# Opening of a graph convolution plus mixture-of-experts kernel: feature rows on one DMA queue, the first matrix piece on another

## The chip, the cores and the metric

The kernel runs on one core of one Trainium2 chip. The metric is the device time of one execution in microseconds (us). Engine names in the profile: PE is TensorE, DVE is VectorE, ACT is ScalarE, POOL is GpSimd, SP is SyncE, which only issues transfers. SP and ACT each own a hardware queue of transfers; the profile calls SP's q1 and ACT's q10.

## What is computed

With N = 10000 nodes, D = 128 and a 10000 x 10000 float32 matrix `adj`:

```python
def gnn(user_feat, item_feat, adj, W_item, b_item, W_user, b_user):
    h = item_feat @ W_item.T + b_item
    b = user_feat @ W_user.T + b_user
    return relu(adj @ h + b)

x = x + gnn(layernorm(x), item_feat, adj, W_item, b_item, W_user, b_user)
x = x + ffn(layernorm(x), Wr, br, ln_g, ln_b, W1, b1, W2, b2)   # 8 experts, top 2 of them, exact GELU
return x
```

## The kernel before

The program is one instruction stream per engine, written by hand, with semaphores between them. It has three stages. The **opening** computes `h` (10000 x 128) into `h_rows` in SBUF. The **adjacency stage** goes over `adj` in 20 chunks of 512 rows (`U`); each chunk is 6 pieces (`PIECES`) of 13 blocks (`KP`) per partition group, and accumulates `adj @ h` in PSUM. The **expert stage** works on 47 tiles of 512 slots, and a last part adds the results.

**Opening.** `item_feat` is read as 78 blocks (`KT`) of 128 rows, with block t's rows spread over four groups (`NG`) of 32 partitions; every transfer of features, and of `adj`, writes to one such group `g` only (partitions 32g to 32g+31). `FEAT_PARTS` cuts the 78 blocks into parts, each with its own semaphore and four transfers, one per group. The blocks go through PE and ACT in 20 groups of four (`NQ`): PE turns four blocks (L794), ACT copies them from PSUM (L560), PE multiplies by the turned `W_item` (L802), DVE adds the bias into `h_rows` (L942). A small set of constants (`small`, L462) is loaded for later.

**Adjacency.** A piece is loaded in two halves, slots s of `nat` (four slots, so two pieces), each half as four transfers (groups 0 to 3) of 32 partitions x 8 x 416 values, which is 416 KB; a whole piece is eight transfers, 3.41 MB. DVE turns 32 x 32 squares of it into `adjT` (L986; for the first piece of all, L952, one block at a time between the bias additions of the opening). PE then runs 8 blocks in float32 (L815) and 5 blocks as three products each of split operands (L823, L825, L828). The split is made by ACT (`adj_high`, L590) and POOL (`adj_rest`, L696). SP's queue brings groups 0 and 1, ACT's queue groups 2 and 3.

**What orders the start of the adjacency stage.** In chunk 0, piece 0, DVE first waits for `x_loaded`, the load of the chunk's rows of `x` into `xin`, and takes its statistics (L962, L968). Only then does it turn piece 1 (L986) and normalise `x` (L974). POOL's program for piece 0 begins with `rstd(0, k)`, which waits for those statistics, ahead of `h_rest` and `adj_rest` (L683, L685, L692, L696). PE transposes the normalised `x` (L410) after the products of piece 0 and before those of piece 1, so piece 1 can't start before L974 has ended. On SP the load of `x` is issued in `step` at i = 1, behind SP's share of pieces 0 and 1; `rem_nat` follows it, then piece 2.

On ACT, before, `load_features(act, range(NG), (2,))` issues the third part of the features (46 blocks x 4 groups), then `load_adj` for two of four groups of piece 0, all ahead of the first copy of the loop over q (L560).

Of the kernel before, what the change touches and what calls it, by code (L numbers as in the profile page):

```python
# [37 lines left out]
BLK = 32  # L38
# [4 lines left out]
def graph_moe_kernel(nc, x, adj, item_feat, W_item, b_item, W_user, b_user,  # L43
# [4 lines left out]
    NG = P // BLK  # L48
    KT = N // P
    GI = KT * BLK  # L50
# [3 lines left out]
    KP = KT // PIECES  # L54
    J = KP * BLK
    U = 512
# [6 lines left out]
    HR = R // 2  # L63
# [1 line left out]
    WHOLE = KP - SPLIT  # L65
    TS = 2
    SMALL = 7
    FEAT_PARTS = [(0, 8), (8, 32), (32, KT)]
    assert D == P and GI * NG == KT * P and KP * PIECES == KT and 2 * PIECES % NAT == 0 and PIECES % TS == 0

    K = 2
# [15 lines left out]
    with ExitStack() as ctx:  # L87
# [15 lines left out]
        nat = sb("nat", [P, NAT, HR, J])  # L103
# [17 lines left out]
        rows = sb("rows", [P, 2, U // P, K, ROW])  # L121
# [107 lines left out]
        nat_loaded = [sem(f"nat_loaded{s}") for s in range(NAT)]  # L229
# [156 lines left out]
        def load_adj(eng, k, i, ranges):  # L386

            rows = k.rows(adj)
            for s, n, _, a, b in halves(k, i):
                after(eng, adj_turned, k.c * (2 * PIECES) + (n - NAT))  # L390
                for g in ranges:
                    eng.dma_start(nat[g * BLK:(g + 1) * BLK, s, 0:b - a, :],
                                  rows[a * BLK:b * BLK, g * GI + i * J:g * GI + (i + 1) * J]
                                  .rearrange("(r a) j -> a r j", a=BLK)).then_inc(nat_loaded[s], 16)

        def load_features(eng, ranges, parts):

            for n in parts:
                a, b = FEAT_PARTS[n]
                for g in ranges:  # L400
                    eng.dma_start(h_rows[g * BLK:(g + 1) * BLK, a:b, :],  # L401
                                  item_feat[g * GI + a * BLK:g * GI + b * BLK, :].rearrange("(k j) f -> j k f", j=BLK)
                                  ).then_inc(feat_loaded[n], 16)
            if NG - 1 in ranges and len(FEAT_PARTS) - 1 in parts:
                eng.dma_start(h_rows[0:BLK, KT, :], item_feat[REM0:N, :]).then_inc(feat_loaded[-1], 16)
# [42 lines left out]
        def _(sp):  # L448

            for dst, src in [(wi_nat, W_item), (wu_nat, W_user),  # L450
                             (bi_rows[:], b_item.rearrange("(a d) -> a d", a=1).broadcast_to([P, D]))]:
                sp.dma_start(dst, src).then_inc(first_loaded, 16)
            load_features(sp, (0, 1), (0,))
            load_features(sp, range(NG), (1,))
            sp.wait_ge(par_zero, 1)
            small = [(br_rows[:], br.rearrange("(a d) -> a d", a=1).broadcast_to([P, E])),
                     (bu_col[:], b_user.rearrange("(d a) -> d a", a=1)), (wr_sb[:], Wr),
# [2 lines left out]
            assert len(small) == SMALL  # L460
            for dst, src in small:
                sp.dma_start(dst, src).then_inc(consts_loaded, 16)  # L462

            def step(k):
                k2 = k.back(2)
                if k.fixed and k.c == CH:

                    sp.wait_ge(adj_turned, CH * (2 * PIECES))
                    sp.dma_start(w1_raw, W1.rearrange("e d h -> d e h")).then_inc(w1_loaded, 16)
                    for e in range(E):  # L470
                        sp.dma_start(w2_raw[:, e, :].rearrange("p (c d) -> p c d", c=HC), W2[e, :, :].rearrange("(c p) d -> p c d", p=P)
                                     ).then_inc(w2_loaded, 16)
                for i in range(PIECES):
                    if k.there:
                        load_adj(sp, k, i, (0, 1))
                    if i == 1 and k.there:
                        after(sp, x1_ready, k.c - 1)
                        xr = k.rows(x)
                        move_rows(sp, k, lambda t, t0, m: xin[0:m, k.s, t, :], lambda t, t0, m: xr[t0:t0 + m, :],
                                  (xin[:, k.s, :, :], xr.rearrange("(t p) d -> p t d", p=P) if not k.last else None),  # L480
                                  x_loaded[k.s], 16)
                        after(sp, rem_turned, k.c)
                        sp.dma_start(rem_nat[:, 0:k.n // BLK, :],
                                     k.rows(adj)[:, REM0:N].rearrange("(r a) j -> a r j", a=BLK)
                                     ).then_inc(rem_loaded, 16)
                    if i == 2 and k2.there:
                        sp.wait_ge(x1_ready, k2.c + 1)
                        o = k2.rows(x1_dram)
                        move_rows(sp, k2, lambda t, t0, m: o[t0 + (0 if t else SKIP):t0 + m, :],
                                  lambda t, t0, m: x1[(0 if t else SKIP):m, k2.s, t, :],  # L490
                                  (o.rearrange("(t p) d -> p t d", p=P) if not k2.last else None, x1[:, k2.s, :, :]),
                                  x1_stored[k2.s], 16)
# [51 lines left out]

        @block.scalar
        def _(act):
            load_features(act, (2, 3), (0,))
            act.wait_ge(wT_psum, 2)
            act.activation(wiT[:], ps_x[:, 0:D], ACT.Copy).then_inc(wT_ready, 1)
            act.activation(wuT[:], ps_x[:, D:2 * D], ACT.Copy).then_inc(wT_ready, 1)  # L550
            load_features(act, range(NG), (2,))
            load_adj(act, At(0, 0, 0), 0, (2, 3))
            for q in range(NQ):
                if q == 6:
                    load_adj(act, At(0, 0, 0), 1, (2, 3))

                act.wait_ge(feat_turned, q + 1)
                after(act, h_psum, q - 1)
                w = P * len(item_groups[q]) - (P - BLK) * (q == NQ - 1)
                act.activation(featT[:, q % 2, 0:w], bank[4 + q % 2][:, 0:w], ACT.Copy).then_inc(featT_ready, 1)  # L560
# [370 lines left out]
        def _(dve):  # L931
            dve.wait_ge(first_loaded, 16 * 3)
            for q in range(NQ):

                dve.wait_ge(h_psum, q + 1)
                for n, t in enumerate(item_groups[q]):
                    if t == KT:
                        dve.tensor_tensor(h_rows[0:BLK, t, :], bank[6 + q % 2][0:BLK, n * P:(n + 1) * P],
                                          bi_rows[0:BLK, :], ALU.add).then_inc(h_ready, 1)
                full = [t for t in item_groups[q] if t < KT]  # L940
                w = len(full)
                ins = dve.tensor_tensor(h_rows[:, full[0]:full[0] + w, :],  # L942
                                        bank[6 + q % 2][:, 0:w * P].rearrange("p (k d) -> p k d", d=D),
                                        bi_rows[:].unsqueeze(1).to_broadcast([P, w, D]), ALU.add)
                ins.then_inc(h_ready, 1)
                if q >= NQ - KP:

                    j = q - (NQ - KP)
                    if j == 0:
                        dve.wait_ge(nat_loaded[0], 16 * NG)  # L950
                        dve.wait_ge(nat_loaded[1], 16 * NG)
                    ins = dve.transpose(adjT[:, 0, j, :], nat[:, 0:2, :, :].rearrange("p s r j -> p (s r) j")  # L952
                                        [:, :, j * BLK:(j + 1) * BLK])
# [322 lines left out]
```

## Time and profile before

| | us |
|---|---|
| median of 3 runs | 1809.58 |
| the three runs | 1800.19, 1811.41, 1809.58 |
| the profiled execution | 1797.68, of it span 1795.9 |
| opening: until the first product of the adjacency stage | 69.35 |
| adjacency stage | from there to about 1400 |

The profile is one execution, and starts are counted from the start of its span. A row of the timeline gives start, duration, engine, line, operation, and output<-input; "x4" means four of them merged in one row, and brackets show the idle time before it and what ended it. ACTq and SPq rows are the issuing of transfers, not the transfers themselves.

### The profile page before, as it was taken

What the parts mean: (1) busy time and instruction counts of PE and PEld (TensorE: products, weight loads), DVE (VectorE), ACT (ScalarE), POOL (GpSimd) and SP (SyncE); (2) the same over time, 40 slices, a digit from 0 to 9 for tenths busy, and PEclk for the clock granted to TensorE, in tenths of its full rate; (3) what the DMA queues carried; (4) which work ended last, traced back from release to release, by engine and by line L of the source; (5) the groups of instructions that cost most, each with busy time, mean ns of one, the idle gap of its engine ahead of it and who ended that gap; (6) DMA issues with size and microseconds to landing.
All of it is one profiled execution on the core that took longest, in us unless ns stands there. A gap on an engine that the chain in (4) does not pass through costs nothing.

```text
span 1795.9 us, 23813 instructions
## 1 busy us (share of the span) xinstructions
PE 1663.3 (93%) x6278; PEld 1056.1 (59%) x6278; DVE 1525.3 (85%) x2512; ACT 600.0 (33%) x549; POOL 1228.4 (68%) x1115
## 2 busy tenths in 40 slices
PE   1999999999999999999999999999997599999970
PEld 1755555555555555555555555555566478888850
DVE  0968898998998998998998998998997678888855
ACT  0422222222222222222222222222222288888850
POOL 0376668678678678678678678678677547777870
PEclk9999999999999999999999999999999599999995
DMA  9799999999999999999999999999977632222218
GB/s 224 211 326 322 331 304 340 305 316 346 298 323 351 299 318 347 315 311 335 321 312 334 326 311 334 324 312 328 325 241 213 160 108 82 82 82 81 82 58 348
DMA packets 346625, 479.90 MB, mean 267 GB/s; under 512 B 34040, under 2 KB 337744, under 8 KB 345808
## 3 DMA queue, kind: packets, MB, share of 16 engines
q1 hardware_dynamic: 198080, 247.04, 46.4%
q10 hardware_dynamic: 137424, 209.51, 36.2%
q0 software_dynamic: 11072, 22.76, 3.7%
q8 instruction: 23, 0.38, 0.1%
q14 instruction: 26, 0.21, 0.0%
HBM read 443.84 MB, written 35.37 MB: 267 GB/s over the span
## 4 chain that ended last, share of the span: by engine, by line
PE 43%; DVE 24%; issue 13%; POOL 13%; DMA 4%; ACTq 2%; SPq 1%; DVEq 0%; ACT 0%; POOLq 0%
PE bank L815 25%; DVE adjT L986 13%; POOL y_slots L767 10%; PE bank L828 4%; PE bank L823 4%; PE bank L825 4%; DVE xn L974 4%; DMA y_far<-y_slots 2%; POOL expert_regions L705 2%; DVE rows L1039 1%; DVE ln_stats L962 1%; ACTq L401 1%; PE bank L802 1%; POOL adj_rest L696 1%; PE bank L410 1%
## 5 line engine op out<-in xcount | busy, mean ns | idle before, releaser
L986 DVE STREAM_TRANSPOSE adjT<-nat 128x3328 f32<-128x3328 f32 x238 | 834.3, 3543 | 87.4 <-PE bank L828 87.4
L696 POOL TENSOR_TENSOR adj_rest<-adjT,adj_high 128x512 fp32r<-128x512 f32 (+1 forms) x600 | 732.8, 1254 | 214.2 <-ACT adj_high L590 214.1
L815 PE MATMUL bank<-adjT,h_rows 128*128 128x512 f32 (+1 forms) x1920 | 831.0, 586 | 1.8 <-DVE h_rows L957 1.8
L815 PEld LDWEIGHTS bank<-adjT,h_rows 128*128 128x128 f32 x1920 | 359.0, 190 | 414.7 <-issue 403.4
L590 ACT ACTIVATE adj_high<-adjT 128x2560 fp32r<-128x2560 f32 (+1 forms) x120 | 274.9, 2291 | 795.7 <-PE bank L828 795.7
L767 POOL DMA_INDIRECT y_slots<-spare,place_now x188 | 231.3, 1231 | 103.1 <-issue 65.0
L823 PE MATMUL bank<-adj_high,h_high 128*128 128x512 f32 (+1 forms) x600 | 278.7, 465 | 0.0
L828 PE MATMUL bank<-adj_rest,h_high 128*128 128x512 f32 (+1 forms) x600 | 234.1, 390 | 2.5 <-POOL adj_rest L696 1.4
L825 PE MATMUL bank<-adj_high,h_rest 128*128 128x512 f32 (+1 forms) x600 | 231.3, 386 | 0.0
L705 POOL DMA_INDIRECT expert_regions<-rows,dest x158 | 159.0, 1006 | 41.2 <-issue 39.9
L825 PEld LDWEIGHTS bank<-adj_high,h_rest 128*128 128x128 f32 x600 | 112.9, 188 | 46.5 <-issue 27.3
L823 PEld LDWEIGHTS bank<-adj_high,h_high 128*128 128x128 f32 x600 | 112.9, 188 | 46.2 <-issue 27.3
L907 PE MATMUL bank<-x_hi,w1s 128*128 128x512 f32 x376 | 130.9, 409 | 2.9 <-DVE x_lo L1201 2.9
L828 PEld LDWEIGHTS bank<-adj_rest,h_high 128*128 128x128 f32 x600 | 112.6, 188 | 31.5 <-POOL adj_rest L696 8.5
L626 ACT ACTIVATE nat<-bank,b1s 128x512 f32<-128x512 f32 x188 | 128.8, 689 | 1.3 <-PE bank L907 0.6
L919 PE MATMUL bank<-h_hi,w2s 128*128 128x512 f32 x376 | 120.8, 402 | 2.0 <-DVE h_lo L1219 2.0
L683 POOL TENSOR_TENSOR ln_var_eps<-ln_mean_var,eps 128x4 f32<-128x4 f32 (+1 forms) x60 | 12.4, 207 | 154.1 <-DVE ln_mean_var L968 153.4
L1219 DVE TENSOR_TENSOR h_lo<-nat,h_hi 128x2048 fp32r<-128x2048 f32 x47 | 107.3, 2282 | 2.9 <-ACT h_hi L632 2.9
L632 ACT ACTIVATE h_hi<-nat 128x2048 fp32r<-128x2048 f32 x47 | 90.1, 1917 | 0.0
L580 ACT ACTIVATE gT<-bank,bu_col 128x512 f32<-128x512 f32 (+1 forms) x20 | 13.6, 678 | 210.1 <-PE bank L878 210.1
L907 PEld LDWEIGHTS bank<-x_hi,w1s 128*128 128x128 f32 x376 | 71.8, 191 | 18.6 <-DVE x_lo L1201 3.5
L919 PEld LDWEIGHTS bank<-h_hi,w2s 128*128 128x128 f32 x376 | 67.2, 189 | 14.2 <-issue 2.2
(151 smaller groups left out, 1462.6 us busy)
## 6 DMA issues: line engine op xcount, KB each, us to landing
nat<-in_adj SPq DMA_DIRECT2D x468, 416.0 KB, 7.9
nat<-in_adj ACTq DMA_DIRECT2D x468, 416.0 KB, 8.2
spare<-expert_regions SPq DMA_DIRECT2D x47, 260.0 KB, 2.9
y_near<-y_slots SPq DMA_DIRECT2D x3, 1792.0 KB, 10.2
xin<-in_x SPq DMA_DIRECT2D x19, 256.0 KB, 9.6
x_kept<-x SPq DMA_DIRECT2D x19, 256.0 KB, 10.6
y_slots<-spare,place_now POOLq DMA_INDIRECT x188, 2.3
h_rows<-in_L_gnn_item_feat ACTq DMA_DIRECT2D x4, 736.0 KB, 24.4
```

Source lines behind the costliest of these rows:

```text
L590: act.activation(adj_high[:, :, 0:k.n], adjT[:, i % TS, WHOLE:KP, 0:k.n], ACT.Copy).then_inc(adj_high_ready, 1)
L626: act.activation(h_full[:, k.s, m, :], bank[m][:], ACT.Gelu, bias=b1s[:, k.s, m:m + 1]).then_inc(gelu_ready, 1)
L696: pool.tensor_tensor(adj_rest[:, i % TS, WHOLE + j, 0:k.n], adjT[:, i % TS, WHOLE + j, 0:k.n], adj_high[:, j, 0:k.n].bitcast(F32), ALU.sub ...
L705: pool.indirect_dma_start(out=region_dram, out_offset=bass.IndirectOffsetOnAxis(ap=dest[0:m, k.s, n * 4 + t:n * 4 + t + 1], axis=0), in_=r ...
L767: pool.indirect_dma_start(out=y_slots, out_offset=bass.IndirectOffsetOnAxis(ap=place_now[:, k.s, t:t + 1], axis=0), in_=y_rows[:, k.s, t, ...
L815: pe.matmul(acc[k.s][:, 0:k.n], h_rows[:, i * KP + j, :], adjT[:, i % TS, j, 0:k.n], start=(i == 0 and j == 0), stop=False)
L823: pe.matmul(acc[k.s][:, 0:k.n], h_high[:, i, j, :], adj_high[:, j, 0:k.n], start=False, stop=False)
L825: pe.matmul(acc[k.s][:, 0:k.n], h_rest[:, at, :], adj_high[:, j, 0:k.n], start=False, stop=False)
L828: ins = pe.matmul(acc[k.s][:, 0:k.n], h_high[:, i, j, :], adj_rest[:, i % TS, WHOLE + j, 0:k.n], start=False, stop=False)
L907: ins = pe.matmul(bank[m][:], w1s[:, k.s, w, m * P:(m + 1) * P], xp[:, k.s, :], start=(n == 0), stop=(n == 2))
L919: ins = pe.matmul(bank[5][:], w2s[:, b.s, w, m * D:(m + 1) * D], hp[:, b.s, m, :], start=(m == 0 and n == 0), stop=(m == HC - 1 and n == 2))
L986: dve.transpose(adjT[:, i % TS, :, a * BLK:b * BLK].rearrange("p k (r a) -> p r k a", a=BLK), nat[:, s, 0:b - a, :].rearrange("p r (k j) - ...
```

## The change

SP now issues all of `item_feat`, in six parts (8, 16, 16, 16, 12 and 10 blocks), each of four transfers. Part 0 comes first, then the seven small constants, then the other parts. Behind them stand all eight transfers of piece 1 of chunk 0, then `x`, `rem_nat` and piece 2 (groups 0 and 1) as before. ACT issues no features. It issues piece 0 of chunk 0 with all four groups: three transfers at its start and one each ahead of the copies q = 1, 3, 5, 7 and 9. On DVE the one-block turns of piece 0 stand behind groups 9 to 18, one each, and the last three behind group 19; before they stood behind groups 7 to 19, one each.

```diff
-    FEAT_PARTS = [(0, 8), (8, 32), (32, KT)]
+    FEAT_PARTS = [(0, 8), (8, 24), (24, 40), (40, 56), (56, 68), (68, KT)]
+    FIRST_TURN = 9
...
+        def load_first(eng, parts):
+
+            rows = adj[0:U, :]
+            for s, g in parts:
+                eng.dma_start(nat[g * BLK:(g + 1) * BLK, s, :, :],
+                              rows[s * HR * BLK:(s + 1) * HR * BLK, g * GI:g * GI + J]
+                              .rearrange("(r a) j -> a r j", a=BLK)).then_inc(nat_loaded[s], 16)
...
-            load_features(sp, (0, 1), (0,))
-            load_features(sp, range(NG), (1,))
+            load_features(sp, range(NG), (0,))
             sp.wait_ge(par_zero, 1)
...
             for dst, src in small:
                 sp.dma_start(dst, src).then_inc(consts_loaded, 16)
+            load_features(sp, range(NG), range(1, len(FEAT_PARTS)))
 
             def step(k):
                 k2 = k.back(2)
+                starting = k.fixed and k.c == 0
...
                 for i in range(PIECES):
-                    if k.there:
-                        load_adj(sp, k, i, (0, 1))
+                    if k.there and not (starting and i == 0):
+                        load_adj(sp, k, i, range(NG) if starting and i == 1 else (0, 1))
...
         def _(act):
-            load_features(act, (2, 3), (0,))
+            first_parts = [(s, g) for s in range(2) for g in range(NG)]
+            load_first(act, first_parts[0:3])
             act.wait_ge(wT_psum, 2)
...
-            load_features(act, range(NG), (2,))
-            load_adj(act, At(0, 0, 0), 0, (2, 3))
             for q in range(NQ):
-                if q == 6:
-                    load_adj(act, At(0, 0, 0), 1, (2, 3))
+                if q % 2 == 1 and q < 10:
+                    load_first(act, first_parts[3 + q // 2:4 + q // 2])
...
-                if q >= NQ - KP:
-
-                    j = q - (NQ - KP)
+                turns = range(q - FIRST_TURN, KP if q == NQ - 1 else q - FIRST_TURN + 1) if q >= FIRST_TURN else ()
+                for j in turns:
                     if j == 0:
                         dve.wait_ge(nat_loaded[0], 16 * NG)
                         dve.wait_ge(nat_loaded[1], 16 * NG)
```

ACT's program from its start to the copies of the groups (`adjT<-bank`, since the copied features share space with `adjT`). Before:

```order
L401 DMA h_rows<-in_L_gnn_item_feat 32x8x128 x2
L549 ACT_TABLE_LOAD
L549 ACTIVATE wiT<-bank 128x128
L550 ACTIVATE wuT<-bank 128x128
L401 DMA h_rows<-in_L_gnn_item_feat 32x46x128 x4
L405 DMA h_rows<-in_L_gnn_item_feat 32x128
L392 DMA nat<-in_adj 32x8x416 x4
L560 ACTIVATE adjT<-bank 128x512 x6
L392 DMA nat<-in_adj 32x8x416 x4
L560 ACTIVATE adjT<-bank 128x512 x13
```

The same place now:

```order
L401 DMA nat<-in_adj 32x8x416 x3
L560 ACT_TABLE_LOAD
L560 ACTIVATE wiT<-bank 128x128
L561 ACTIVATE wuT<-bank 128x128
L569 ACTIVATE adjT<-bank 128x512
L401 DMA nat<-in_adj 32x8x416
L569 ACTIVATE adjT<-bank 128x512 x2
L401 DMA nat<-in_adj 32x8x416
L569 ACTIVATE adjT<-bank 128x512 x2
```

The first copy stood behind nine large transfers and now stands behind none but the three at the start; three more pairs of copies with one transfer ahead follow.

SP's program from the first features to the load of `x` (`xin<-in_x`) and behind it. Before:

```order
L401 DMA h_rows<-in_L_gnn_item_feat 32x8x128 x2
L401 DMA h_rows<-in_L_gnn_item_feat 32x24x128 x4
L462 DMA br_rows<-in_L_ffn_br 128x8
...
L462 DMA adjT<-in_L_ffn_b 8x128
L392 DMA nat<-in_adj 32x8x416 x8
L423 DMA xin<-in_x 128x4x128
L483 DMA rem_nat<-in_adj 32x16x32
L392 DMA nat<-in_adj 32x8x416 x24
```

The same place now:

```order
L410 DMA h_rows<-in_L_gnn_item_feat 32x8x128 x4
L470 DMA br_rows<-in_L_ffn_br 128x8
...
L470 DMA adjT<-in_L_ffn_b 8x128
L410 DMA h_rows<-in_L_gnn_item_feat 32x16x128 x12
L410 DMA h_rows<-in_L_gnn_item_feat 32x12x128 x4
L410 DMA h_rows<-in_L_gnn_item_feat 32x10x128 x4
L414 DMA h_rows<-in_L_gnn_item_feat 32x128
L393 DMA nat<-in_adj 32x8x416 x8
L432 DMA xin<-in_x 128x4x128
L493 DMA rem_nat<-in_adj 32x16x32
L393 DMA nat<-in_adj 32x8x416 x24
```

Ahead of `x` stood 32 blocks of features (part 0 only for groups 0 and 1) and eight transfers of `adj`; now all 78 blocks for all groups and eight transfers of `adj` (piece 1 alone, all groups).

DVE's program at the end of the opening, now:

```order
L947 TENSOR_TENSOR h_rows<-bank,bi_rows 32x128
L951 TENSOR_TENSOR h_rows<-bank,bi_rows 128x256
L960 STREAM_TRANSPOSE adjT<-nat 128x512 x3
L965 MEMSET h_rows 16x128
L970 BN_STATS ln_stats<-xin 128x6 x4
L976 BN_AGGR ln_mean_var<-ln_stats 128x2 x4
L994 STREAM_TRANSPOSE adjT<-nat 128x8x13x32 x2
L982 TENSOR_SCALAR xn<-xin,ln_mean_var,ln_rstd 128x128 x4
```

Before, the third of these rows was a single turn. The statistics of `x` (L970, L962 before) stand ahead of the turning of piece 1 in both.

## Rows read from the trace of the kernel before

**Rows 1.** The page: span, and busy time of four engines.

```profile
span 1795.9 us, 23813 instructions
...
PE 1663.3 (93%) x6278; PEld 1056.1 (59%) x6278; DVE 1525.3 (85%) x2512; ACT 600.0 (33%) x549; POOL 1228.4 (68%) x1115
```

**Rows 2.** Waits to 1400 us, TensorE: total us, times, longest.

```profile
PE bank L802 <- ACT adjT L560: 30.8, 1, 30.8
PE bank L777 <- DMA bi_rows<-in_L_gnn_b_item: 5.4, 1, 5.4
```

**Rows 3.** Timeline of the opening: start, duration, engine, line, operation.

```profile
0.78 0.39 SPq L452 DMA_DIRECT2D adjT<-in_L_gnn_W_item  x1
...
6.46 20.32 ACTq L401 DMA_DIRECT2D h_rows<-in_L_gnn_item_feat  x3
...
19.93 2.58 SPq L423 DMA_DIRECT2D xin<-in_x  x1
...
26.81 8.61 ACTq L405 DMA_DIRECT2D h_rows<-in_L_gnn_item_feat  x1
35.45 3.36 ACTq L392 DMA_DIRECT2D nat<-in_adj  x4
38.85 1.09 ACT L560 ACTIVATE adjT<-bank 128x512 f32<-128x512 f32 x2 [32.30 <-issue]
...
60.94 0.47 PEld L794 LDWEIGHTS bank<-ident,h_rows 128*128 128x128 f32 x4
...
62.27 0.47 PEld L794 LDWEIGHTS bank<-ident,h_rows 128*128 128x128 f32 x4
...
68.14 0.40 DVE L942 TENSOR_TENSOR h_rows<-bank,bi_rows 128x256 f32<-128x256 f32 x1
68.47 0.68 DVE L952 STREAM_TRANSPOSE adjT<-nat 128x512 f32<-128x512 f32 x1
```

**Rows 4.** Timeline, first pieces of the adjacency stage.

```profile
69.22 0.80 DVE L962 BATCH_NORM_STATS2 ln_stats<-xin 128x6 f32<-128x128 f32 x4
...
69.35 8.83 PE L815 MATMUL bank<-adjT,h_rows 128*128 128x512 f32 x16 [1.77 <-DVE h_rows L957]
...
70.46 7.14 DVE L986 STREAM_TRANSPOSE adjT<-nat 128x3328 f32<-128x3328 f32 x2
...
70.70 0.20 POOL L683 TENSOR_TENSOR ln_var_eps<-ln_mean_var,eps 128x4 f32<-128x4 f32 x1 [67.27 <-DVE ln_mean_var L968]
...
74.74 6.24 POOL L696 TENSOR_TENSOR adj_rest<-adjT,adj_high 128x512 fp32r<-128x512 f32 x5 [1.19 <-ACT adj_high L590]
...
77.53 5.04 DVE L974 TENSOR_SCALAR xn<-xin,ln_mean_var,ln_rstd 128x128 f32<-128x128 f32 x4
...
82.62 0.66 PE L410 MATMUL bank<-ident,xn 128*128 128x128 f32 x4 [1.01 <-DVE xn L974]
...
83.11 7.03 PE L815 MATMUL bank<-adjT,h_rows 128*128 128x512 f32 x16
```

**Rows 5.** Transfers, 5 to 10 us: packets, MB, rate; features alone, SP's queue.

```profile
DMA packets 2042, 1.02 MB, mean 205 GB/s; under 512 B 42, under 2 KB 2042, under 8 KB 2042
```

**Rows 6.** Transfers, 20 to 25 us: both queues, share of 16 engines.

```profile
q1 hardware_dynamic: 494, 0.79, 83.2%
q10 hardware_dynamic: 491, 0.25, 28.5%
```

**Rows 7.** Transfers, 30 to 35 us, the same columns.

```profile
q1 hardware_dynamic: 664, 1.05, 82.8%
q10 hardware_dynamic: 657, 0.34, 29.4%
```

**Rows 8.** Transfers, 50 to 55 us: `adj` on ACT's queue alone.

```profile
DMA packets 667, 1.04 MB, mean 208 GB/s; under 512 B 42, under 2 KB 667, under 8 KB 667
```

**Rows 9.** Transfers, 85 to 95 us: `adj` on both queues.

```profile
q1 hardware_dynamic: 1141, 1.79, 54.9%
q10 hardware_dynamic: 1119, 1.75, 51.7%
```

**Rows 10.** All transfers: count, KB of each, us from issue to landing.

```profile
adjT<-in_L_gnn_W_item SPq DMA_DIRECT2D x1, 64.0 KB, 2.4
```

**Rows 11.** Transfers, 10 to 15 us: features on both queues.

```profile
DMA packets 2407, 1.22 MB, mean 243 GB/s; under 512 B 33, under 2 KB 2407, under 8 KB 2407
```

## The prediction

> **What bounds the kernel now.** I read the page first, then the waits, then the timeline of the first 90 us, then the transfers in windows of 5 us.
>
> TensorE is busy 93% of a span of 1795.9 us [rows 1]. Up to 1400 us it has one large wait: 30.8 us, once, for ACT's copy L560; the next one, for the first constants, is 5.4 [rows 2]. The timeline shows why. From 6.46 us ACT stands at the issue of the large feature transfers (three of them take 20.32 us, the short L405 8.61, the four of `adj` 3.36), and its first copy comes at 38.85 [rows 3]. From there one group takes 62.27 - 60.94 = 1.33 us, so 20 groups take 27 us, and the last turn of piece 0 ends at 68.47 + 0.68 = 69.15 [rows 3]. The adjacency stage starts at 69.35 [rows 4]. Behind it PE is all but full, so what the opening saves reaches the end, if nothing else is late at its end.
>
> What can be late is x. Three engines hang on its load: DVE's statistics start at 69.22, POOL's first step waits for them until 70.70 and only then makes `adj_rest` (its 5 steps end at 74.74 + 6.24 = 80.98), and DVE turns piece 1 behind them and normalises x until 77.53 + 5.04 = 82.57; PE passes L410 at 82.62 and begins piece 1 at 83.11 [rows 4]. In other words, piece 1 begins 13.9 us after the start of the statistics, however early piece 0 was turned. Before, x was issued at 19.93 [rows 3] and long there.
>
> **The change, part by part.**
>
> *ACT's stall.* It goes. The first copy no longer stands behind nine issues. By itself this is worth up to about 31 us [rows 2], until the features arrive too late.
>
> *Prices of packets.* The windows give what a packet occupies. Features have packets of 512 B, `adj` of 1664 B (416 values). A feature packet alone: 5 us / 2042 = 2.45 ns [rows 5]. An `adj` packet alone: 5 us / 667 = 7.5 ns [rows 8]. Where both queues have work they take turns packet by packet: 494 against 491, and 664 against 657 [rows 6, 7]. A pair of one of each then takes 5 us / 492 = 10.2 ns, or 5 us / 660 = 7.6 ns. In the first window both queues write into partitions 0 to 63 (SP groups 0 and 1 of `adj`, ACT group 1 of the features), in the second ACT writes group 2. So an `adj` packet beside features adds 7.7 or 5.1 ns; in the changed kernel the groups meet in all combinations, and I take the middle, 6.4. A pair of two `adj` packets takes 10 us / 1130 = 8.8 ns where SP's goes to the lower half and ACT's to the upper [rows 9]; where both go to the same half I take twice the price of one, 15 ns, since rows 6 show no gain there (2.45 + 7.5 = 10).
>
> *When the features are in.* SP's queue holds 384 packets of weights and bias, 78 x 128 + 32 = 10016 of features and about 440 small ones: 10840 x 2.45 ns = 26.6 us. ACT's eight transfers of piece 0 are 2048 packets, all asked for before the last parts are through: 2048 x 6.4 ns = 13.1 us. The first transfer, 128 packets or 0.3 us of data, was issued at 0.78 [rows 3] and landed 2.4 us later [rows 10]; I split the other 2 us evenly, 1 us ahead of the data and 1 us behind. So the queue starts at 1.8: 1.8 + 26.6 + 13.1 = 41.5 us. Bounds: 38.8 with 5.1 ns, 44.2 with 7.7. Two queues of features did 2407 packets in 5 us [rows 11], 2.08 ns each; that advantage of before is given up.
>
> *End of the opening.* The last part has three groups. From the turning of group 17 (62.27) to the last bias addition (68.54) it was 6.3 us [rows 3]; then three turns of 0.68 us come instead of one. So piece 0 is turned at 41.5 + 1 + 6.3 + 2.1 = 50.9 us, against 69.15: 18 us earlier. The five issues between ACT's copies cost 0.3 to 1 us each here, covered by the wait for features.
>
> *When x is in.* Piece 1, 2048 packets, starts on SP's queue at 41.5. It is alone until ACT, at 50.9, asks for groups 2 and 3 of piece 2, which flow from about 52. By then 10.5 us / 7.5 ns = 1400 packets are through. The next 136 go to group 1: 136 x 8.8 = 1.2 us. The last 512 go to groups 2 and 3, where ACT's go: 512 x 15 = 7.7 us. That is 60.9. The 512 packets of x meet ACT's last 376: 376 x 8.9 (between 7.6 and 10.2) = 3.3 us, and 0.3 for the rest: 64.6, landed at 65.6.
>
> *What that leaves.* The statistics start at 65.6 instead of 69.22: 3.6 us gained. ACT's `adj_high` is ready long before, so POOL's 1.19 us wait for it [rows 4] goes; DVE's normalising, at 1.26 us each, runs beside POOL's work and may follow it. Between 0 and 1.2, I take 0.6. The PE gap in piece 0 (its first eight blocks end near 60, the split ones wait for POOL until about 70) costs nothing, since PE waits for L974 anyway: at most 8.83 - 7.03 = 1.8 us [rows 4], if the first products of piece 1 run at the lower clock. Piece 2's groups 0 and 1 follow x on SP's queue: 512 short packets (1.3 us) and 1024 x 7.5 = 7.7 us, landed at about 75; DVE asks for them at 65.6 + 13.3 = 79. That is hidden by 4 us. From piece 1 on the order is that of before.
>
> **Sum.** 1797.7 - 3.6 - 0.6 = 1793.5 us for an execution like the profiled one. That one is the fastest of the four on record; their mean is 1804.7 and the median of three 1809.58. I place the forecast at the mean, 1804.7 - 4.2 = 1800.5.
>
> **The rivals.**
>
> *The queue doesn't matter (8 in 100).* If two queues' rates held for one, features at 243 GB/s [rows 11] and `adj` at 354 (3.54 MB in 10 us [rows 9]), the 5.4 MB of weights and features and 6.8 MB of two pieces would take 22 and 19 us; x would land at 44, the turns end near 43, and 25 us would be gained: 1772 by the profiled execution. Against it stand 205 and 208 GB/s for a queue alone [rows 5, 8]. The Trainium skill (DMA: Bandwidth & Descriptors, "Issuing engines are not separate DMA queues") says that issuing on several engines only saves issue time; by it this rival would hold, and rows 5, 8 and 9 speak against it.
>
> *Less contention (12 in 100).* If piece 1 stays alone to its end, it is through at 41.5 + 15.4 = 56.9, x at 58.2, landed at 59.2: 10 us gained, 1787.
>
> *x just as late as DVE was (12 in 100).* With 7.7 ns per packet everything is 2.7 us later, x at 68.3, and the lower clock costs 1.8: no change, 1797.
>
> *ACT stalls again, slower (8 in 100).* ACT's queue filled before: three issues took 20.32 us and the short L405 8.6 [rows 3]. If the five issues between the copies wait for a place each time, the groups go at that pace. Five short ones of 2.6 us, as SP's load of x took [rows 3], make 13 us and stay within the 18. From 18 us in total on the opening ends later than 69: at 5 x 8.6 = 43 us it would be 25 us later, 1823. For it: the wait for a queue is what this trace shows. Against: ACT's queue then held 5888 packets, now 256 at a time behind the first 768.
>
> **How the numbers follow.** The forecast has 60 in 100: 1 to 9 us gained. About 1% (18 us) is what a measurement of this kernel can tell from no change. Faster by over 1% needs the first rival: 0.08. Slower by over 1% needs the last one in its heavy form: 0.03. The rest, 0.89, is within. The range takes 11 us of gain off the fastest execution, 1787, and 2 us of loss on the median, 1812; it leaves out the first and the last rival.
>
> **What would show it.** In the changed profile: L569 (the copy, L560 before) starts near 10 us and runs at intervals of the features; SP alone moves 205 GB/s where ACT asks for nothing; the features are in at 39 to 44; the last one-block turn (L960) ends near 51; DVE waits for x, 10 us and more, at L970; PE has a gap in piece 0 before its split products, and begins piece 1 near 79. The prediction is wrong if DVE doesn't wait for x, or if piece 1 begins before 70 or after 84.

## The result and the profile after

The changed kernel takes 1797.64 us (median of 4 runs, 1791.84 to 1801.08) against 1809.82 of the kernel before in the same comparison (1800.19 to 1811.41). The ratio is 0.9936, with a 95% interval of 0.991 to 0.9962: faster by 0.64%, less than the 1% named in the prediction. In the profiled executions the span went from 1795.9 to 1790.1 us.

The page, with the lines that answer to [rows 1]:

```profile
span 1790.1 us, 23828 instructions
...
PE 1668.9 (93%) x6278; PEld 1059.1 (59%) x6278; DVE 1525.4 (85%) x2512; ACT 598.5 (33%) x549; POOL 1233.3 (69%) x1115
```

The shares tell nothing, since the change is in the first 85 us of 1790. The waits do. TensorE's up to 1400 us, with the same columns as [rows 2]:

```profile
PE bank L868 <- DVE mask L1090: 12.6, 2, 7.9
PE bank L803 <- DMA h_rows<-in_L_gnn_item_feat: 10.7, 3, 5.9
PE bank L786 <- DMA bi_rows<-in_L_gnn_b_item: 8.3, 1, 8.3
PE bank L419 <- DVE xn L982: 5.2, 2, 3.9
```

The wait of 30.8 us for ACT's copy is gone. In its place PE waits for features three times (L803 is L794 of before), at most 5.9 us. DVE has a wait of its own, up to 100 us:

```profile
DVE ln_stats L970 <- DMA xin<-in_x: 5.5, 1, 5.5
```

The timeline of the opening, to be read beside [rows 3]:

```profile
8.28 29.89 SPq L410 DMA_DIRECT2D h_rows<-in_L_gnn_item_feat  x20
...
28.96 0.69 DVE L951 TENSOR_TENSOR h_rows<-bank,bi_rows 128x512 f32<-128x512 f32 x1 [0.64 <-PE bank L811]
...
36.12 1.11 PE L803 MATMUL bank<-ident,h_rows 128*128 128x128 f32 x4 [5.87 <-DMA h_rows<-in_L_gnn_item_feat]
...
37.03 1.91 PE L811 MATMUL bank<-wiT,adjT 128*128 128x128 f32 x8
38.21 0.84 SPq L414 DMA_DIRECT2D h_rows<-in_L_gnn_item_feat  x1
...
39.10 5.25 SPq L393 DMA_DIRECT2D nat<-in_adj  x8
...
44.39 1.97 SPq L432 DMA_DIRECT2D xin<-in_x  x1
...
54.22 1.86 DVE L960 STREAM_TRANSPOSE adjT<-nat 128x512 f32<-128x512 f32 x3
```

ACT's first copy comes at 13.44 us instead of 38.85, and its copies now go on as soon as there are features. The longest wait, 5.87 us, is that of group q = 10, which needs the fourth part of the features. The opening ends at 54.22 + 1.86 = 56.1 us instead of 69.15. The issue of x moved from 19.93 to 44.39. What follows, beside [rows 4]:

```profile
56.28 10.04 PE L824 MATMUL bank<-adjT,h_rows 128*128 128x512 f32 x16 [2.95 <-DVE h_rows L965]
...
61.74 0.87 DVE L970 BATCH_NORM_STATS2 ln_stats<-xin 128x6 f32<-128x128 f32 x4 [5.51 <-DMA xin<-in_x]
...
63.05 7.14 DVE L994 STREAM_TRANSPOSE adjT<-nat 128x3328 f32<-128x3328 f32 x2
...
63.29 0.20 POOL L692 TENSOR_TENSOR ln_var_eps<-ln_mean_var,eps 128x4 f32<-128x4 f32 x1 [59.85 <-DVE ln_mean_var L976]
...
66.09 6.25 POOL L705 TENSOR_TENSOR adj_rest<-adjT,adj_high 128x512 fp32r<-128x512 f32 x5
...
70.11 4.08 DVE L982 TENSOR_SCALAR xn<-xin,ln_mean_var,ln_rstd 128x128 f32<-128x128 f32 x4
...
74.24 0.66 PE L419 MATMUL bank<-ident,xn 128*128 128x128 f32 x4 [1.34 <-DVE xn L982]
...
74.74 7.03 PE L824 MATMUL bank<-adjT,h_rows 128*128 128x512 f32 x16
```

Piece 0 starts 13.1 us earlier (56.28 against 69.35), the statistics of x 7.5 us earlier (61.74 against 69.22), and piece 1 8.4 us earlier (74.74 against 83.11). Of the 13 us about 5 are lost to the load of x (DVE waits 5.51 for it). The 8.4 us are kept. The last product of a chunk (L878 before, L887 after; its first and last start stand in the row, for chunks 0 and 19) comes in the kernel before at

```profile
L878 PE MATMUL bank<-rem_T,h_rows x40: 401/588/692, 135.5 to 1381.8; 32*128 32x512 f32 x38, 32*128 32x288 f32 x2
```

and in the changed one at

```profile
L887 PE MATMUL bank<-rem_T,h_rows x40: 401/588/692, 127.1 to 1373.8; 32*128 32x512 f32 x38, 32*128 32x288 f32 x2
```

The end of chunk 0 (the first start in this row) holds the opening and the first chunk and nothing behind them, so it is used below beside the timed runs. Each such number comes from one profiled execution. The opening alone ended at 69.35 and 69.64 us in the two profiles of the kernel before, and chunk 0 at 135.5 and 135.8.

### The profile page after: what moved, and what is told of

Same layout as the page of the kernel before. It is cut to its first block, busy times and chain, and to the rows that moved or that the text cites. A ratio compares the mean times of both kernels' runs of the same rounds, so it can differ in the third digit from the quotient of the medians.

```text
span 1790.1 us, 23828 instructions
## 1 busy us (share of the span) xinstructions
PE 1668.9 (93%) x6278; PEld 1059.1 (59%) x6278; DVE 1525.4 (85%) x2512; ACT 598.5 (33%) x549; POOL 1233.3 (69%) x1115
## 4 chain that ended last, share of the span: by engine, by line
PE 63%; DVE 15%; issue 7%; POOL 7%; DMA 4%; SPq 3%; DVEq 0%; ACT 0%; POOLq 0%; ACTq 0%
PE bank L824 31%; DVE adjT L994 8%; PE bank L928 6%; PE bank L916 6%; PE bank L837 5%; PE bank L832 5%; PE bank L834 5%; POOL y_slots L776 2%; DVE xn L982 2%; POOL adj_rest L705 2%; PE bank L419 2%; SPq L410 2%; DMA y_far<-y_slots 2%; POOL expert_regions L714 2%; PE bank L425 1%
## 5 line engine op out<-in xcount | busy, mean ns | idle before, releaser
L776 POOL DMA_INDIRECT y_slots<-spare,place_now x188 | 236.0, 1255 | 100.8 <-issue 60.7
```

What stands on the lines that cost most here:

```text
L776: pool.indirect_dma_start(out=y_slots, out_offset=bass.IndirectOffsetOnAxis(ap=place_now[:, k.s, t:t + 1], axis=0), in_=y_rows[:, k.s, t, ...
```

## The experiments

**Theory A**: in chunk 0 everything hangs on the load of x; piece 1 starts 13 us after it, and the end of the kernel moves with it. **Rivals**: the earlier opening is what gains, and x has slack (D); piece 1, now on one queue, is as late as x (C); a part of the gain comes from elsewhere (B).

### The changed kernel again

No edit.

> The changed kernel itself, timed more often, beside the others. In its profile the opening ended at 56.3 us instead of 69.35, x landed at 61.7 and piece 1 began at 74.7 instead of 83.1. Theory A (everything in chunk 0 hangs on the load of x, and the end of the kernel moves with it): 8 us below before, ratio 0.9955 with about 0.2% of scatter. Theory B (the median difference of 12 us is real and half of it comes from elsewhere): ratio 0.993.

1792.34 us against 1805.44, ratio 0.9925 (0.9908 to 0.9942): 13.1 us. The opening is as in the first profile: DVE waits 6.6 us for x, and chunk 0 ends at 128.0, 7.5 us before that of the kernel before. The timed difference is 5.6 us larger than that. The ratio is the one that B named. But the three runs that follow were compared with the same runs of the kernel before, and there too the timed difference is 4 to 5.5 us larger than that of the trace, also where the change's gain is gone. So these microseconds are no property of this change.

### x ahead of piece 1

```diff
                 for i in range(PIECES):
-                    if k.there and not (starting and i == 0):
-                        load_adj(sp, k, i, range(NG) if starting and i == 1 else (0, 1))
-                    if i == 1 and k.there:
+                    if k.there and i == (0 if starting else 1):
                         after(sp, x1_ready, k.c - 1)
                         xr = k.rows(x)
...
+                    if k.there and not (starting and i == 0):
+                        load_adj(sp, k, i, range(NG) if starting and i == 1 else (0, 1))
+                    if i == 1 and k.there:
```

(In later chunks x also changes place with SyncE's share of piece 1.)

> The changed kernel with the load of x ahead of piece 1 on SyncE's queue instead of behind it. Theory A: x lands near 43 us, DVE no longer waits for it and starts its statistics at 56.3, when the opening ends, and piece 1 begins near 69.5 instead of 74.7: 5 us faster than the changed kernel. Rival C (piece 1 itself is as late as x, since it now comes through one queue at 213 GB/s): its second half lands near 58.5 and is asked for at 61, so at most 1 us is lost; if C held, piece 1 would begin near 74 again and the gain be 0 to 1 us.

Measured: 1787.98 us, ratio 0.99 (0.9882 to 0.9918), 4.4 us under the changed kernel of the same comparison. DVE's row of the timeline has no wait any more:

```profile
56.94 0.80 DVE L971 BATCH_NORM_STATS2 ln_stats<-xin 128x6 f32<-128x128 f32 x4
...
58.17 7.14 DVE L995 STREAM_TRANSPOSE adjT<-nat 128x3328 f32<-128x3328 f32 x2
```

The statistics start right behind the opening, and the turning of piece 1 doesn't wait for its data either, so C falls. TensorE reaches piece 1 at 70.85. Chunk 0 ends at

```profile
L888 PE MATMUL bank<-rem_T,h_rows x40: 401/588/692, 123.3 to 1374.8; 32*128 32x512 f32 x38, 32*128 32x288 f32 x2
```

4.7 us before the changed kernel of the same comparison (128.0). Both measures agree with A's 5. The timed runs alone would be a weak proof: the two intervals, 0.9882 to 0.9918 and 0.9908 to 0.9942, overlap a little. The trace and the next run carry the argument.

### x behind piece 2

```diff
-                    if i == 1 and k.there:
+                    if k.there and i == (2 if starting else 1):
                         after(sp, x1_ready, k.c - 1)
                         xr = k.rows(x)
...
+                    if i == 1 and k.there:
                         after(sp, rem_turned, k.c)
```

(In chunk 0 x now stands behind `load_adj` of i = 2. `rem_nat` keeps its place at i = 1, and so it too goes ahead of x there.)

> The changed kernel with the load of x behind SyncE's four transfers of piece 2 in chunk 0. The opening is untouched and still ends near 56. Theory A: x lands 8 to 9 us later, near 70, and piece 1 begins near 83: the whole gain over the kernel before is lost (ratio 1.000). Rival D (the gain is that of the earlier opening, the load of x has slack): no difference to the changed kernel.

Measured: 1803.56 us, ratio 0.999 (0.9977 to 1.0002), 11.2 us slower than the changed kernel of the same comparison. The opening is the same (it ends at 55.9), and DVE stands 16 us:

```profile
71.88 0.87 DVE L971 BATCH_NORM_STATS2 ln_stats<-xin 128x6 f32<-128x128 f32 x4 [15.95 <-DMA xin<-in_x]
```

Chunk 0 ends at 139.0, 11.0 us later than in the changed kernel. Against the kernel before the trace shows 3.5 us more, the timed runs 1.9 less: the whole gain of the change is lost by the place of one load of 256 KB. D falls, A stands.

### The matrix's first piece later on ACT's queue

```diff
-    FIRST_TURN = 9
+    FIRST_TURN = 12
...
-                if q % 2 == 1 and q < 10:
-                    load_first(act, first_parts[3 + q // 2:4 + q // 2])
+                if 7 <= q < 12:
+                    load_first(act, first_parts[q - 4:q - 3])
```

> The changed kernel with five of ACT's transfers of piece 0 ahead of the copies q = 7 to 11 instead of 1, 3, 5, 7 and 9, and the one-block turns from group 12 on instead of 9. Features meet fewer matrix packets, so PE no longer waits near 31 to 37 us for the fourth part of the features and the opening ends near 50 instead of 56. The packets on SyncE's queue ahead of x are the same, but ACT's piece 2 is asked for earlier and competes with piece 1. Theory A: x lands at 62 to 65, so nothing is gained or 0 to 3 us are lost, although the opening is 6 us shorter. Rival D: 6 us faster than the changed kernel.

Measured: 1794.74 us, ratio 0.9936 (0.9917 to 0.9955). That is 2.4 us more than the changed kernel, which the intervals can't tell from nothing. The fourth part of the features did come in time: from 17.57 us on, PE ran the groups from q = 2 without a gap to q = 13 at 32.3, and then waited only 2.1 us, for the fifth part. But the opening didn't end at 50 as expected; DVE waited for the piece:

```profile
DVE adjT L960 <- DMA nat<-in_adj: 8.6, 1, 8.6
DVE ln_stats L970 <- DMA xin<-in_x: 3.7, 1, 3.7
```

It ended at 58. Each of the two orders tried left one of the two loads late: the features (waited for until 36.1) or the piece (until 43.1). The load of x came at 61.90, as in the changed kernel (61.74): the packets ahead of it on SyncE's queue are the same. Chunk 0 ended at 128.9. Since the opening was not shortened, this run doesn't decide between A and D; the two runs that move x do.

### Two queues for the features

The second question was what a queue costs. **Theory Q**: a queue alone, writing to 32 partitions at a time, moves about 210 GB/s; two with opposite halves of the partitions move more. **Rival E**: the queues share one rate.

```diff
-    FIRST_TURN = 9
+    FIRST_TURN = 14
...
-            load_features(sp, range(NG), (0,))
+            load_features(sp, (0, 1), (0,))
...
-            load_features(sp, range(NG), range(1, len(FEAT_PARTS)))
+            load_features(sp, (0, 1), range(1, len(FEAT_PARTS)))
...
-                    if k.there and not (starting and i == 0):
-                        load_adj(sp, k, i, range(NG) if starting and i == 1 else (0, 1))
+                    if k.there:
+                        load_adj(sp, k, i, (0, 1))
...
-            load_first(act, first_parts[0:3])
+            load_features(act, (2, 3), (0, 1))
...
-                if q % 2 == 1 and q < 10:
-                    load_first(act, first_parts[3 + q // 2:4 + q // 2])
+                if q < 8:
+                    load_features(act, (2 + q % 2,), (2 + q // 2,))
+                elif q < 16:
+                    i, s, g = (q - 8) // 4, (q - 8) // 2 % 2, 2 + q % 2
+                    act.dma_start(nat[g * BLK:(g + 1) * BLK, 2 * i + s, :, :], ...)
```

(Against the version with x ahead of piece 1, whose place for x it keeps.)

> A version meant to beat both: the six parts of the features go on both queues at once (SyncE groups 0 and 1, ScalarE groups 2 and 3, one transfer between two copies, two parts ahead of the first), pieces 0 and 1 are shared by the queues as in the kernel before, x stands right behind the features on SyncE's queue, and the one-block turns begin with group 14. Theory Q (a queue alone that writes to 32 partitions is limited to about 210 GB/s, two with opposite halves are not): the features flow at 280 to 290 GB/s and are in near 21 us, pieces 0 and 1 at 340 to 350, in near 42; PE goes through the groups without a wait, the opening ends near 44, x is there by then and piece 1 begins near 58: chunk 0 ends 24 us earlier than before, ratio 0.984 to 0.987. Rival E (the queues share one rate, issuing on two saves issue time only): everything moves at 210 to 230 GB/s as in the changed kernel, 12 MB take 53 us, the opening ends near 50 or later and piece 1 begins past 66.

Measured: 1785.77 us against 1803.14, ratio 0.9897 (0.9882 to 0.9913). The opening ended at 54.4 instead of 44, and chunk 0 at 120.2, 15.3 us earlier than in the kernel before, not 24. The transfers show which part of the expectation failed. From 10 to 15 us:

```profile
DMA packets 2174, 1.08 MB, mean 216 GB/s; under 512 B 66, under 2 KB 2174, under 8 KB 2174
...
q1 hardware_dynamic: 1648, 0.82, 94.1%
q10 hardware_dynamic: 526, 0.26, 26.7%
```

From 20 to 25 us:

```profile
DMA packets 2757, 1.38 MB, mean 276 GB/s; under 512 B 96, under 2 KB 2757, under 8 KB 2757
...
q1 hardware_dynamic: 1369, 0.70, 60.7%
q10 hardware_dynamic: 1388, 0.69, 60.4%
```

From 10 to 15 us ACT's queue had little to move, 526 of 2174 packets, and the rate was near that of one queue. Where both had work all the time, from 20 to 25 us, it was 276 GB/s, and 349 to 385 from 30 to 40 us for the matrix. A queue quite alone moved 215 GB/s, from 20 to 25 us of the version with piece 0 later:

```profile
DMA packets 2166, 1.07 MB, mean 215 GB/s; under 512 B 70, under 2 KB 2166, under 8 KB 2166
...
q1 hardware_dynamic: 2166, 1.07, 121.9%
```

So E falls. But ACT's queue ran dry early, since ACT issues between copies and the copies waited for features. Its share of the features took until near 30 us, not 21, and the piece was in at 41.5, where DVE had waited 5.5 us.

What do the two queues give beyond the place of x, which this version shares with the one before? In the trace chunk 0 ends at 120.2 against 123.3, 3.1 us earlier. The timed ratios, 0.9897 and 0.99, show no difference.

### Both queues on the same half

```diff
-            load_features(sp, (0, 1), (0,))
+            load_features(sp, (0, 2), (0,))
...
-            load_features(act, (2, 3), (0, 1))
+            load_features(act, (1, 3), (0, 1))
```

(Against the version with the features on both queues, and the same in its later parts.)

> The version with the features on both queues, with one edit: SyncE brings groups 0 and 2, ScalarE groups 1 and 3, so that at a time both queues write features to partitions 0 to 63 or both to 64 to 127. In the version before it, with groups 0 and 1 against 2 and 3, features on both queues moved at 276 GB/s (20 to 25 us), a queue alone at 216. Theory Q in its form by halves (what limits a queue alone is the half of the partitions, not the queue): two queues on the same half move no more than one, 205 to 220 GB/s, the features are in 4 to 6 us later and chunk 0 ends later by up to that. Rival G (the limit is one of the queue): 270 to 280 GB/s again and no difference in the end.

From 20 to 25 us, with both queues at work:

```profile
DMA packets 2357, 1.16 MB, mean 232 GB/s; under 512 B 88, under 2 KB 2357, under 8 KB 2357
```

232 GB/s against 276. The expectation's 216 for a queue alone is from a window in which ScalarE's queue moved 526 of 2174 packets; a queue really alone moved 205 to 228 with these packets (205 from 10 to 15 and 228 from 36 to 41 us in the changed kernel, 215 above). So two queues on one half are near the rate of one. What is left of an advantage may come from times when they were out of step and met in opposite halves; the trace doesn't show which half a packet went to. Chunk 0 ended at 122.0, 1.8 us later, less than the 4 to 6 expected for the features. DVE waited for the piece behind them in both versions (5.3 and 5.5 us). Timed, this version had 1782.87 us against 1798.31, ratio 0.9911 (0.9891 to 0.9932), which can't be told from the one before it. The rates speak for it that what limits a queue alone is in large part the half of the partitions it writes to. [Rows 6] and [rows 7] say the same: there the two queues' sum was 207 GB/s (1.04 MB in 5 us) with both in the lower half and 278 (1.39 MB) with one in each.

### The kernel before without ACT's stall

```diff
-    FEAT_PARTS = [(0, 8), (8, 32), (32, KT)]
+    FEAT_PARTS = [(0, 8), (8, 32), (32, 44), (44, 56), (56, 68), (68, KT)]
+    FIRST_TURN = 12
...
-            load_features(act, range(NG), (2,))
-            load_adj(act, At(0, 0, 0), 0, (2, 3))
             for q in range(NQ):
-                if q == 6:
-                    load_adj(act, At(0, 0, 0), 1, (2, 3))
+                if q in (0, 2, 4, 6):
+                    load_features(act, range(NG), (2 + q // 2,))
+                if q in (8, 12):
+                    load_adj(act, At(0, 0, 0), (q - 8) // 4, (2, 3))
```

> The kernel before with ACT's stall alone taken away: SyncE's program stays that of before, ACT issues the last 46 blocks of features in four parts ahead of the copies q = 0, 2, 4 and 6, and its shares of pieces 0 and 1 ahead of q = 8 and q = 12; the one-block turns begin with group 12. Theory Q: without moving the features to one queue, more is gained than by the change, since two queues carry the features and x stays early on SyncE's queue: the opening ends near 48, piece 1 begins near 62, chunk 0 ends about 20 us earlier than before, ratio 0.987 to 0.990. Rival F (ACT's queue stalls again at every issue between copies): the groups go at the pace of the issues, the opening ends near 60 and the gain is at most 9 us.

Measured: 1799.09 us, ratio 0.9979 (0.9968 to 0.9989), 4.0 us under the kernel before, where Q had asked for 20, and 2.1 in the trace (chunk 0 ends at 133.4). Rival F was right here:

```profile
ACT adjT L561 <- issue: 16.1, 2, 12.1
```

Four transfers of 320 packets and one of 32 ahead of the copy of q = 6, with others still queued, held it up by 12.1 us; four of 384 ahead of that of q = 4 did so by 4.0. F's 60 for the end of the opening was still too early: it ended at 67.0, since PE also waited 5.0 us for features and DVE 2.8 for piece 0. In the changed kernel, with one transfer of 256 packets ahead of every second copy, each of the five issues takes 0.32 to 0.35 us. So taking the large issues away from before the first copy isn't enough; it matters too how much of them stands between the copies. What in the changed kernel does it, the smaller transfers, the larger distance or the emptier queue, wasn't tried one by one.

### The kernel before again

> The kernel before, profiled again beside the others. In timed runs it was 13 us slower than the changed one, in the profiles only 6, and 7.5 to 8.4 at the end of chunk 0. If chip or execution make the difference, its profile here again ends chunk 0 at 136 to 137 us (first ReLU of the accumulator), with a span of 1796 to 1800. If something in its opening is slower in other executions, that may show as a later end of chunk 0, up to 5 us.

1802.33 us, the same as the kernel before in its comparison (0.9992, 0.9979 to 1.0006). Its opening is that of the profile shown, its adjacency stage isn't:

```profile
L878 PE MATMUL bank<-rem_T,h_rows x40: 401/588/692, 135.8 to 1387.5; 32*128 32x512 f32 x38, 32*128 32x288 f32 x2
```

From chunk 0 to chunk 19 it takes 1251.7 us here and 1246.3 in the profile shown. The same program differs by 5.4 us in a stage that the change doesn't touch, and the profile on which the prediction rested was the quicker of the two. In the eleven profiles of this document this stretch takes 1246.1 to 1252.8 us, so no difference between kernels in it goes beyond what one kernel shows by itself.

### Both queues, filled sooner

```diff
-    FIRST_TURN = 14
+    FIRST_TURN = 13
...
-            load_features(act, (2, 3), (0, 1))
+            load_features(act, (2, 3), (0, 1, 2))
...
-                if q < 8:
-                    load_features(act, (2 + q % 2,), (2 + q // 2,))
-                elif q < 16:
+                if q < 6:
+                    load_features(act, (2 + q % 2,), (3 + q // 2,))
+                elif q < 14:
```

(Against the version with two parts ahead of the first copy; the indices of the pieces behind move with q.)

> The version with the features on both queues, with ScalarE's share of the first three parts ahead of its first copy instead of two, everything behind it on its queue two groups earlier, and the one-block turns from group 13 on instead of 14. In the version before it ScalarE's queue had run dry at 5 to 15 us (1342 packets against 3498), and the piece's last transfer landed at 41.5, where DVE waited 5.5 us. Theory Q: both queues are busy from the start, the piece is in near 36, the opening ends at 47 to 50 instead of 54.4, and chunk 0 ends 19 to 22 us earlier than in the kernel before: ratio 0.986 to 0.988. If DVE still waits for the piece at 41, nothing changes.

Measured: 1782.58 us against 1798.31, ratio 0.9913 (0.9896 to 0.9929). The opening ended at 52.6 and chunk 0 at 119.0, 16.5 us before the kernel before and 1.2 before the version with two parts. DVE's wait for the piece fell from 5.5 to 3.6 us. The expected 19 to 22 us weren't reached: from 20 to 25 us SyncE's queue did 1524 packets and ACT's 607, at 209 GB/s, so ACT's queue ran short again, only later. Both versions on two queues beat the changed kernel in the trace by 7 to 9 us at the end of chunk 0. But 4.7 of these belong to the place of x. Against the version with x first and one queue for the features they are 3.1 and 4.3 us earlier in the trace, and no faster in the timed runs (0.9897 and 0.9913 against 0.99).

### All runs together

"Timed" is the median less that of the kernel before in the same comparison, "trace" the end of chunk 0 less 135.5.

| kernel | timed, us | trace, us |
|---|---|---|
| changed, first comparison | -12.2 | -8.4 |
| changed again | -13.1 | -7.5 |
| x ahead of piece 1 | -17.5 | -12.2 |
| x behind piece 2 | -1.9 | +3.5 |
| piece 0 later | -10.7 | -6.6 |
| two queues | -17.4 | -15.3 |
| stall alone | -4.0 | -2.1 |
| kernel before again | -0.8 | +0.3 |
| same half | -15.4 | -13.5 |
| two queues, sooner | -15.7 | -16.5 |

The four kernels of the second comparison, "changed again" to "piece 0 later", stand 4.1 to 5.6 us lower timed than in the trace, "two queues" and "stall alone" 2.1 and 1.9, the last two 1.9 lower and 0.8 higher. In the second and third comparison the kernels keep their order and, to within 1.5 us, their distances. In the last one they don't: 3.0 us apart in the trace, 0.3 timed. So a few microseconds between two kernels are shown only where both columns have them. The kernel before had medians of 1809.82, 1805.44, 1803.14 and 1798.31 in the four comparisons, and the offsets of the last three fall roughly with it, but that of the first, 3.8, doesn't fit that order. Since a kernel before that is itself slow or quick moves all its neighbours alike, the offset is hardly an effect of the opening. What in the adjacency or expert stage makes it differ between comparisons wasn't tried and stays open.

## Why the prediction was right or wrong

The total held: 1797.64 us lies in the range of 1787 to 1812 and 2.9 us from the forecast of 1800.5; within 1% was given 0.89. The mechanism held too: the stall goes and x is waited for in its place. Two of the steps below missed, and that the total came so near is in part luck (see the sum). Of the steps:

- **The stall goes, and the load of x takes its place.** Right. The two experiments that move x alone moved the end by -4.4 and +11.2 us.
- **Packet prices.** Right. A queue alone was taken at 205 to 208 GB/s and did 205 from 10 to 15 us and 214 from 45 to 50 (228 from 36 to 41).
- **"Piece 0 is turned at 50.9 us"** failed: it was 56.1. The step took it that the features' last part would be the one waited for, with three groups behind it. PE waited instead for the fourth part, until 36.12 us (5.87 of waiting), with the ten groups q = 10 to 19 still to come. The packets ahead explain it: of the 2487 from 25 to 35 us 958 were ACT's. The prediction's own prices give this wait too. Up to the end of the fourth part SyncE's queue has 384 + 440 + 7168 = 7992 packets, and ACT's 2048 all go before it: 1.8 + 19.6 + 13.1 + 1 = 35.5 us. The prices weren't wrong; the question which part is waited for wasn't asked. From there seven groups of 1.33 us lead to q = 17, at 44.8 instead of 42.5. The rest of the delay is TensorE's clock, which the step left out:

```profile
36.00:42.00 6.00, 5.88 (x29) 5.88 (x30) 1.77 (x3) 1.19 (x2) 0.00 (x0) 0.53 1.23 227
```

This is the window from 36 to 42 us: busy time of the five engines, then the granted clock, the share of the DMA engines and GB/s. The third number from the end, 0.53, says that most of the window ran at the lower level of 1.2 GHz, after PE had stood for 5.87 us. The seven groups took 12.0 us (q = 10 began at 36.12, q = 17 at 48.14) instead of 9.3. So of the 5.2 us by which the step missed, 2.3 are the part that it didn't look at, 0.6 the later end of that part, and 2.7 the clock; the end of the opening, 0.5 shorter than forecast, gave some back.
- **Contention of piece 1 with ACT's piece 2** failed, in the main as a consequence. The prediction let ACT ask at 50.9, which made x late by 6.4 us (65.6 against the 59.2 of the rival with less contention). ACT asked at 56.1, and up to 60 us its queue moved 3 packets. x was issued at 44.39 and landed 17.3 later, at 61.7: between the forecast and that rival. So DVE waited 5.5 us, not "10 us and more".
- **The chain behind x.** Predicted 13.4 less 0.6 from the start of the statistics to L419; it was 74.24 - 61.74 = 12.5. POOL's wait for ACT of 1.19 us went, as said. TensorE's granted clock was 0.50 from 56 to 62 us (the lower level, 1.2 GHz, after a wait of 2.95 us), and the first eight blocks took 10.04 us instead of 8.83. Here this cost nothing, because PE had to wait for L982.
- **Sum.** 4.2 us were forecast for chunk 0, 8.4 came. The term that was too small is the start of the statistics, 3.6 us forecast and 7.5 measured. The rest of the timed 12.2 us isn't in chunk 0. The change was forecast as 4.2 us and measured as 12.2, so the nearness of 1797.64 to 1800.5 comes from where the forecast was placed, at the mean of four executions, 7 us above the profiled one and 5 below the median of the comparison. That part is luck. The profiled execution of the changed kernel, at 1791.84, was 1.7 us under the 1793.5 of the sum.
- **The rivals.** "The queue doesn't matter" fell with the rates of 205 to 228 against 276 GB/s. "Less contention" came half true, as said. "x just as late" fell: the statistics started 7.5 us earlier. The ACT stall of the last rival didn't come in the changed kernel, but it did where four transfers stood ahead of a copy.

## What to carry to other kernels

When a queue is refilled, ask of every load behind the moved ones who stands and waits for it: here 256 KB of x, issued behind 3.4 MB that nobody needed so soon, took back 5 us, and one exchange of two loads returned them. When several parts of a load are waited for in turn, work out the arrival of each, not of the last alone. Loads that write to a quarter of the partitions each move faster on two queues with opposite halves (276 against 205 to 228 GB/s); here that was worth 3 to 4 us in the trace and nothing that the timed runs could tell. An engine that also computes should have little to issue between its own steps: one transfer of 256 packets at a time cost 0.32 to 0.35 us, four of 320 as much as 12.1.

## What the runs showed of the hardware

- Transfers to 32 partitions each moved 205 to 228 GB/s on one queue, 276 on two writing to opposite halves of the partitions and 232 on two writing mostly to the same half (packets of 512 B, windows of 5 us). With packets of 1664 B they moved 208 to 223 on one queue and 349 to 385 on two with opposite halves. The Trainium skill (SBUF — State Buffer, "Door 1: The DMA port swizzle") says that partitions 0 to 31 reach only half of the ports, that adding 32 stays on the same ones and that adding 64 goes to the others. The traces agree: 276 against 232 GB/s, and 278 against 207 in [rows 7] and [rows 6].
- Two queues with work take turns packet by packet, whatever the packets' size (1369 and 1388, with 512 B each; 494 and 491 in [rows 6] with 1664 and 512 B). The queue with the long packets gets the larger share of the bytes (0.79 against 0.25 MB in [rows 6]).
